# Order of the first weight loads and of the second unit's projections in a recurrent and gated layer

## What was changed

GpSimd issues the weights of both first groups (except v of group 1) at once, in the order k0, q0, v0, k1, q1, without waiting for tiles of x. The second tile of x is loaded at once beside the first; the third and fourth wait for the landing of q0 in place of v0. TensorE makes k and q of the second unit (u = 1) in step 0, behind the transposes of the second tile and ahead of v of the first unit, and leaves them out of step 1. The order of the work on VectorE, ScalarE and GpSimd's additions stays.

```diff
--- before.py
+++ after.py
@@ -268,9 +268,10 @@
                 e.dma_start(wgb[:], wg_h).then_inc(wg_in, 16)
                 weights(0, "k", 0)
                 e.iota(t1k[:, 0:128], pattern=[[1, 128]], channel_multiplier=-1, **kw).then_inc(iota_done, 1)
-                e.wait_ge(x_in[1], 16)
                 weights(1, "q", 0)
                 weights(2, "v", 0)
+                weights(3, "k", 1)
+                weights(4, "q", 1)
                 for w in range(NU + 2):
                     if w == 3:
                         e.wait_ge(xn_act, 4)
@@ -288,10 +289,6 @@
                         e.tensor_tensor(t1k[:], t1k[:], t2k[:], ALU.add).then_inc(k_add, 1)
                         e.wait_ge(q_rot, w + 1)
                         e.tensor_tensor(t1q[:], t1q[:], t2q[:], ALU.add).then_inc(q_add, 1)
-                    if w == 1:
-                        e.wait_ge(x_in[1], 32)
-                        weights(3, "k", 1)
-                        weights(4, "q", 1)
 
                     if w in (27, 31):
                         o = 0 if w == 27 else 3
@@ -361,9 +358,9 @@
                 e.dma_start(bg_sb[:], bg_h).then_inc(bg_in, 16)
                 rope_load(0)
                 rope_load(1)
-                e.wait_ge(w_in[0][1], 16)
                 x_load(1)
-                e.wait_ge(w_in[2][1], 16)
+
+                e.wait_ge(w_in[1][1], 16)
                 x_load(2)
                 x_load(3)
                 for w in range(NU + 2):
@@ -568,8 +565,14 @@
                     if k1 == KT:
                         mm.then_inc(wo_mm, 1)
 
+                def project_ahead():
+
+                    e.wait_ge(xnT_act, 4)
+                    project(1, "k")
+                    project(1, "q")
+
                 for w in range(-1, NU + 2):
-                    if 0 <= w < NU:
+                    if 0 <= w < NU and w != 1:
                         if SEQ[w][0] == 0:
                             e.wait_ge(xnT_act, 2 * (SEQ[w][1] + 1))
                         project(w, "k")
@@ -590,6 +593,8 @@
                         transpose_x(t, w)
                     for t in at_step(w - 1):
                         decays(t, w)
+                    if w == 0:
+                        project_ahead()
                     if 0 <= w < NU:
                         project(w, "v")
                     if w == NU:
```

## The computation

```python
def reference(x, Wq, Wk, Wv, Wg, bg, Wo, bo, wq_gate, s_gate, wq_up, s_up, wq_down, s_down):
    xn = layernorm(x)                                   # x [8, 2048, 2048]
    # recurrent layer: 16 heads of 128
    q, k, v = split(xn @ Wq), split(xn @ Wk), split(xn @ Wv)
    q, k = rope(q), rope(k)
    beta = clip(sigmoid(xn @ Wg + bg), 0.8, 0.9995)
    pq, pk = elu(q) + 1, elu(k) + 1
    for t in range(2048):
        S = S * b_t + pk_t (x) v_t
        z = z * b_t + pk_t
        y_t = (pq_t S) / (pq_t . z + 1e-6)
    s = y @ Wo + bo
    # gated layer, 5632 wide, with 8-bit weights: W = (wq - 128) * scale
    g = silu(qlinear(silu(qlinear(xn, wq_gate)) * qlinear(xn, wq_up), wq_down))
    return x + s * g
```

## The kernel as it stood

| | before |
|---|---|
| time, median of 3 runs | 2834.05 us (2830.67 to 3366.48) |
| profiled execution | 2827.07 us, span 2825.5 us |
| TensorE busy in the span | 2722.2 us (96%) |
| VectorE, ScalarE, GpSimd busy | 51%, 34%, 11% |
| bytes by DMA | 283.91 MB |
| q0, the queue of GpSimd's loads | 172.04 MB, 35.3% of 16 engines |

### Its profile

The page is one execution under the profiler, slowest core; times in us unless marked ns, Lnnn a source line. Parts: engine busy times, 40 slices in busy tenths (PEclk is TensorE's granted clock), DMA queues, the critical chain, the costliest instruction groups (busy, mean ns, idle before and its releaser), DMA issues.

```text
span 2825.5 us, 42445 instructions; the slowest of 8 cores (2813.6 to 2825.5 us)
## 1 busy us (share of the span) xinstructions
PE 2722.2 (96%) x14704; PEld 1309.8 (46%) x14896; DVE 1436.3 (51%) x2511; ACT 959.4 (34%) x1035; POOL 323.1 (11%) x382
## 2 busy tenths in 40 slices
PE   4999999999999999999999979999999999999999
PEld 2555555555555444444444434444444444444444
DVE  2666666666665000666666643222667766642222
ACT  2555554333333112444444410001444444420000
POOL 0222222332222000000000000000000000000000
PEclk8999999999999999999999999999999999999999
DMA  7611115501113543444444468988544455558886
GB/s 153 132 58 43 58 49 104 103 22 73 55 63 48 141 112 97 78 87 90 90 90 85 85 142 155 159 156 155 107 84 85 88 90 90 90 96 159 165 157 125
DMA packets 73680, 283.91 MB, mean 100 GB/s; under 512 B 8576, under 2 KB 16896, under 8 KB 54784
## 3 DMA queue, kind: packets, MB, share of 16 engines
q0 software_dynamic: 27792, 172.04, 35.3%
q1 hardware_dynamic: 45680, 109.13, 14.5%
HBM read 409.14 MB, written 44.04 MB: 160 GB/s over the span
## 4 chain that ended last, share of the span: by engine, by line
PE 88%; DMA 5%; DVE 3%; issue 2%; ACT 1%; POOL 0%; DVEq 0%; ACTq 0%; SPq 0%; POOLq 0%
PE pb L626 37%; PE pb L659 21%; PE pb L440 18%; PE pb L566 8%; DMA wsl<-wv 2%; DMA ein_x<-xT 1%; DVE bnst L669 1%; DMA wsl<-wk 1%; PE pb L537 1%; PE pb L503 1%; PE pb L533 1%; PE pb L451 0%; PE pb L474 0%; PE pb L483 0%; DMA xb<-x 0%
## 5 line engine op out<-in xcount | busy, mean ns | idle before, releaser
L440 PE MATMUL pb<-wsl,xnT 128*128 128x512 bf16 x2959 | 689.1, 382 | 32.1 <-DMA wsl<-wq 17.2
L659 PE MATMUL pb<-gu,wdb 128*128 128x512 bf16 x2758 | 606.3, 380 | 23.7 <-DVE wdb L899 20.7
L883 DVE TENSOR_TENSOR gset<-pb,gset 128x512 f32<-128x512 f32 x616 | 422.8, 687 | 326.1 <-PE pb L626 295.9
L440 PEld LDWEIGHTS pb<-wsl,xnT 128*128 128x128 f16 x3072 | 293.2, 98 | 350.3 <-issue 37.4
L659 PEld LDWEIGHTS pb<-gu,wdb 128*128 128x128 bf16 x2816 | 275.7, 98 | 354.3 <-issue 23.6
L626 PE MATMUL pb<-xnT,wsum 128*128 128x512 f16 x1408 | 332.6, 379 | 0.0
L1042 ACT ACTIVATE raw<-raw,nzero 128x4096 f16<-128x4096 f16 x88 | 325.4, 3698 | 16.7 <-DMA raw<-wgu 16.7
L626 PE MATMUL pb<-xnT,raw 128*128 128x512 f16 x1408 | 319.7, 380 | 7.0 <-ACT raw L1042 7.0
L626 PE MATMUL pb<-xt,raw 128*128 128x512 f16 x1408 | 318.2, 379 | 0.0
L941 DVE TENSOR_TENSOR eg<-eg,ein_s 128x512 f32<-128x512 f32 x64 | 44.3, 692 | 447.5 <-ACT eg L1089 419.6
L1089 ACT ACTIVATE eg<-pb,sd_sb 128x512 f32<-128x512 f32 x64 | 43.9, 687 | 591.4 <-PE pb L659 591.4
(11 more groups left out here) (107 smaller groups left out, 2406.8 us busy)
## 6 DMA issues: line engine op xcount, KB each, us to landing
raw<-wgu POOLq DMA_DIRECT2D x88, 1024.0 KB, 8.8
wdb<-wd POOLq DMA_DIRECT2D x64, 704.0 KB, 11.1
xb<-x SPq DMA_DIRECT2D x16, 1024.0 KB, 5.0
s_sp<-sst SPq DMA_DIRECT2D x16, 1024.0 KB, 8.0
ein_s<-s_sp SPq DMA_DIRECT2D x64, 256.0 KB, 9.1
ein_x<-xT SPq DMA_DIRECT2D x64, 256.0 KB, 10.5
yT<-eg SPq DMA_DIRECT2D x64, 256.0 KB, 6.4
wsl<-wk POOLq DMA_DIRECT2D x8, 1024.0 KB, 15.5
```

The costliest lines, as they stand in the source:

```text
L440: mm = e.matmul(pb[i][:], xcols(k, c), wsl[slot][:, k * 512:(k + 1) * 512], start=(k == 0), stop=(k == KT - 1))
L659: mm = e.matmul(pb[e_slot(n) % 8][:], wdb[dt % 2][:, k * 128:(k + 1) * 128], gu[:, a:a + 512], start=(k == 0), stop=(k == FKT - 1))
L883: e.tensor_tensor(etiles(m)[new][:], prod(m, p)[:], etiles(m)[i][:], ALU.add).then_inc(signal, 1)
```

## Expected

The prediction took the first 125 us to be bound by transfers of weights and x. It summed 6 us from the second unit and 1.6 us from the second group's v to about 8 us: 2825 us, range 2816 to 2833.

## On the chip

The edit hardly moved the run time (-0.3%).

| | before | after |
|---|---|---|
| time, undisturbed executions | 2829.40 to 2834.05 us | 2820.73 to 2824.34 us |
| ratio, 95% interval | | 0.997 (0.9957 to 0.9983) |
| profiled execution, its span | 2827.07, 2825.5 us | 2823.61, 2822.1 us |
| first scores of the first unit, mean of 8 cores (latest) | 72.33 (74.62) us | 64.45 (65.61) us |
| scores of the fifth unit, mean (latest) | 131.46 (134.34) us | 124.77 (126.03) us |

The account below looks back on a forecast made before the run.

Parts of the forecast that it names:

- The second unit's k and q, moved into the wait for v, are the gain: Head, second unit: k and q (4.37 and about 3.6 us) move into the wait for v0; with the early tile, 6 us.
- The tile's delay: Head: the third tile of x, landing 5.85 us behind v0 and holding up VectorE, would be there already; within the 6 us.
- The first v lands at 58 to 61 us, no gain at that point: Head, first unit: closed holes speed v0, but two x tiles in front of its end cancel that; no gain there.
- 50 us without the hole: Head, q0 and v0 loads: without the idle transfer time at 20 to 32 us, some 8 us, they land near 50.
- the forecast 6 us: Head, second unit: expected to take about 12 us instead of 18, from 61.95 to 80.31 us before.
- The wait of 1.6 us for the second group's v goes: Second group's first unit: TensorE's wait from 121.13 to 122.77 us vanishes, as those weights land near 102; 1.6 us.
- GpSimd stalls on its full queue: Head, ahead of the first k's addition: a possible stall putting v0 near 68 and the kernel about 2838 us; no separate chance.
- What the head saves reaches the end whole: Behind 125 us: TensorE is busy almost throughout, so the head's saving, about 8 us, should reach the end whole.

## Looking back

### Why the prediction of a small gain was right, and its sum only in part

The forecast was 2825 us, 8 us or 0.3% less. Measured was a ratio of 0.997 (0.9957 to 0.9983), about 8.5 us. The kind of gain was foreseen, waits in the head that better ordered loads take away; that the terms added up to the right sum was in part luck.

- **Main cause.** The first unit's scores (the products of its transposed q and k) start when the later of two landings has been worked off: 10.2 us behind the third tile of x, whose statistics and normalisation stand ahead of the first unit's work in the order of VectorE and ScalarE, and, with k and q of the second unit already made, 8.7 us behind the second half of the first v. In the traces with TensorE's new order, and in that of before with the tile alone, this holds within 0.1 us on every core, but for two cores that made v's second half at a lower clock. Before, the tile set it: landed at 64.1 us, scores at 74.29 on the slowest core. The change lets the tile land at 53.9 us and v at 56.4, both, because the weights fill the transfer engines without holes: scores at 65.14. On this core v now sets them, on others it is still the tile, by 0.4 us at most. With TensorE's new order and the tile still behind v the kernel was no faster, neither with the old issue of the weights (first scores at 72.69 us in the mean of the cores, against 72.33 before and 64.45 in the change; ratio 0.9992, 0.9969 to 1.0014) nor with all weights issued at once (75.54 us; ratio 1.0014, 1.0003 to 1.0024), although v then landed at 51 us. With the tile in front of v and the holes left open, v landed at 62.3 us and the ratio was 0.9998 (0.9989 to 1.0007). With both and TensorE's old order the slowest core of a die (four cores) took 2819.7 us (4 dies), against 2826.7 before (41 dies): the loads carry most of the gain, if not all.
- **"The second unit's k and q, moved into the wait for v, are the gain": wrong as put.** The prediction counted a second unit of 12 us in place of 18, and so 6 us, for the moved k and q and the early tile together. With TensorE's new order alone nothing was gained; with the new loads and TensorE's old order six cores had 5.2 of the 6.7 us that the change gains by the fifth unit. The order adds the last 1.5 us there, once the tile is out of the way; what it adds at the end was not shown. The tile's delay had been named, but without a price of its own and without what it held up. On the slowest core the second unit still takes 15.7 us (58.24 to 73.96), not 12, for two reasons: TensorE waits 4.83 us for ScalarE's copy, and then makes its v at a lower clock, in 5.08 us instead of 3.6.
- **"The first v lands at 58 to 61 us, no gain at that point": mis-sized.** The forecast started from 50 us without the hole and added two tiles of 4 to 6 us (which makes 58 to 62). It landed at 56.4 on the slowest core, 58.2 before (only the second half; the first was there at 52.8); in the mean of the cores it gained 1.0 us. And TensorE, kept busy with k and q just before, made the second half of v in 1.89 us at the full clock, against 3.57 before. So v's products ended 3.4 us earlier. This, and the 2.6 us by which the second unit shrank, make up the forecast 6 us by other terms: here the sum was lucky.
- **"The wait of 1.6 us for the second group's v goes": it went, but for another reason.** With the second group's k and q issued as late as before, the two cores that could be read did not wait for that v either. Before, it stood only on the four cores whose first scores came at 74 us or later.
- **"GpSimd stalls on its full queue": no.** All ten halves were issued by 7.7 us.
- **"What the head saves reaches the end whole": on the latest core, 8.1 us are left when the output projection starts** (894.78 to 886.69), and 8.5 at the end by the timed executions. In the mean of the cores it is 6.7 us there, and 2.9 at the end of the two profiled executions. Where the difference goes in the gated layer was not settled.

### To carry to other kernels

When a change reorders one engine and its loads together, ask of each in-order engine what stands in its queue ahead of the work that the next stage waits for: here a prefetch (the statistics of a later tile) held the current unit, and reordering TensorE alone gained nothing. Where such a prefetch stands ahead of current work, put its load so that it lands before the current step's last input, and close the gaps between the loads as well: without that, the tile here only pushed that input back. And when TensorE is made to finish early and then waits, look at its granted clock behind the wait: here the second unit's v took 5.08 us in place of 3.63, which gave part of the gain back.

### What was not expected of the hardware

- **A tile beside a full queue.** A tile of x (1 MB) lands in 5.85 us when no weights are under way, and in 14.83 us beside the queued weights; the weights slow down too (the first v lands at 56.4 us, and at 51.2 where no tile ran beside it), but together they go faster: 209 to 227 GB/s between 44 and 60 us after, where weights alone run at 160 to 174 (28 to 40 us). The Trainium skill, "DMA: Bandwidth & Descriptors", section "Queues, rings and completion order", says that each engine takes turns, packet by packet, between the queues that have work. The trace agrees in that neither queue waits for the other to empty.
- **TensorE's clock in the head.** In the 20 us around the first scores the granted clock was 0.90 before, 0.83 after, 0.52 (nearly all at 1.2 GHz) where TensorE stood waiting for the tile, and 0.98 and 1.00 on two cores where it had no wait. The second unit's v took 3.63 us before, 5.08 after, 4.78 behind the wait for the tile and 3.63 without a wait. The Trainium skill, "TensorE: Matmul & The Clock Gate", section "What's actually happening", says that "the default state is throttled, and activity releases the throttle"; these rows agree. The row of the first 20 us of the kernel before does not show it: granted clock 1.00, though TensorE stood idle up to 15.43 us; its first 16 transposes took 1.87 us, later ones 1.05.
- **The cores fell in two groups before.** On cores 0, 2, 5 and 7 the first scores started at 74.3 to 74.6 us, on the others at 70.0 to 70.4; after, all lie within 63.7 to 65.6 us. So the latest core gained 9.0 us there and the mean 7.9. Before, the transfers parted them: the third tile landed at 64.0 to 64.3 us on the four late cores and at 59.7 to 60.1 on the others. Why theirs were slower is open.
